# A fused embedding, two-layer mixer and expert kernel: patch loads split by columns instead of by chunks, and two PSUM banks instead of four for the experts' hidden groups

## What was changed

In the embedding stage W1 comes in one load and the patches in two, each with 512 of the 1,024 columns of all six chunks; TensorE finishes one bank after the other, with the six chunks as the inner loop, and reports each bank as it is done. In the expert stage the hidden groups go through banks 2 and 3 by turns instead of banks 2, 3, 6 and 7, so TensorE may start group r once ScalarE has read group r-2 (before: r-4). The ring of four tiles for the plain SiLU output in SBUF is as before.

```diff
-        chunk_in = [k.sem(f"chunk_in{q}") for q in range(KP)]
+        patches_in = [k.sem(f"patches_in{n}") for n in range(2)]
...
-            for q in range(KP):
-                sp.dma_start(w1[:, q, :], dram["tok_W1"][:, q, :]).then_inc(chunk_in[q], 16)
-                sp.dma_start(patches[:, q, :], dram["patches"][:, q, :]).then_inc(chunk_in[q], 16)
+            sp.dma_start(w1[:], dram["tok_W1"]).then_inc(patches_in[0], 16)
+            for n in range(2):
+                sp.dma_start(patches[:, :, 512 * n:512 * n + 512],
+                             dram["patches"][:, :, 512 * n:512 * n + 512]).then_inc(patches_in[n], 16)
...
-            for q in range(KP):
-                pe.wait_ge(chunk_in[q], 32)
-                for n in range(2):
-                    for m in range(DM):
+            for n in range(2):
+                pe.wait_ge(patches_in[n], 16 * (2 - n))
+                for m in range(DM):
+                    for q in range(KP):
                         last = nc.tensor.matmul(ps[:, 2 * n + m, :], w1[:, q, m * P:m * P + P],
                                                 patches[:, q, 512 * n:512 * n + 512],
                                                 start=(q == 0), stop=(q == KP - 1))
-                        if q == KP - 1:
-                            last.then_inc(hid, 1)
+                    last.then_inc(hid, 1)
...
-        H_BANKS = (2, 3, 6, 7)
-        NB = len(H_BANKS)
...
-            eng.wait_ge(hid_ready, NH * e + r + 1 + NB)
+            eng.wait_ge(hid_ready, NH * e + r + 3)
...
-            nc.tensor.sem_inc(hid_ready, NB)
+            nc.tensor.sem_inc(hid_ready, 2)
...
-                        last = split_products(nc, ps[:, H_BANKS[r % NB], 0:HC], (w1h[:, q, cols], w1l[:, q, cols]),
+                        last = split_products(nc, ps[:, 2 + r % 2, 0:HC], (w1h[:, q, cols], w1l[:, q, cols]),
...
-                    nc.scalar.activation(hid[:, r % RING, :], ps[:, H_BANKS[r % NB], 0:HC], ACT.Silu)
-                    nc.scalar.activation(hidh[:, f, cols], ps[:, H_BANKS[r % NB], 0:HC], ACT.Silu).then_inc(hid_ready, 1)
+                    nc.scalar.activation(hid[:, r % RING, :], ps[:, 2 + r % 2, 0:HC], ACT.Silu)
+                    nc.scalar.activation(hidh[:, f, cols], ps[:, 2 + r % 2, 0:HC], ACT.Silu).then_inc(hid_ready, 1)
```

## What the kernel has to compute

```python
# patch embedding: patches (16, 64, 768), W1 (768, 256), W2 (256, 256)
patches = _patchify(x, P)
h = jax.nn.silu(jnp.einsum('blk,kd->bld', patches, W1) + b1)
return jnp.einsum('bld,de->ble', h, W2) + b2
...
# experts: 2,256 rows, each sent to its 2 best of 8 experts, at most 706 rows for one expert
h = jax.nn.silu(jnp.einsum('ech,ehf->ecf', buf, w1))      # w1 (8, 256, 1024)
out_buf = jnp.einsum('ecf,efh->ech', h, w2)               # w2 (8, 1024, 256)
pair_out = out_buf[flat_e, slot] * keep[:, None].astype(x.dtype)
combined = jnp.sum(pair_out.reshape(N, K, H) * k_probs[..., None], axis=1)
return combined.reshape(B, T, H) + x
```

## Baseline

| what | value |
|---|---|
| median of 3 runs | 1266.71 us (1266.2 to 1266.94) |
| the profiled execution: time, span | 1266.2 us, 1264.4 us |
| TensorE busy | 986.6 us, 78% of the span |
| VectorE busy | 809.4 us, 64% |
| ScalarE busy | 554.2 us, 44% |
| GpSimd busy | 520.4 us, 41% |
| mean granted TensorE clock | 0.895 |
| TensorE busy from 950 to 1264 us | 277.15 of 314 us, granted clock 0.95 |

### One profiled run, no edit

One profiled execution on the slowest core, in us unless ns is written; L12 is line 12 of the kernel. 1 busy time (PEld: TensorE's weight loads), 2 busy tenths in 40 slices (PEclk: granted clock), 3 DMA queues, 4 the chain that ended last, 5 costly groups with the idle time before them and its releaser, 6 DMA issues. The chain is left out here.

```text
span 1264.4 us, 18030 instructions
## 1 busy us (share of the span) xinstructions
PE 986.6 (78%) x5374; PEld 778.2 (62%) x5374; DVE 809.4 (64%) x1651; ACT 554.2 (44%) x862; POOL 520.4 (41%) x416
## 2 busy tenths in 40 slices
PE   7959958981675976999999999750532999999996
PEld 3547735661343655666666666540422999999996
DVE  1756865546896425999999999587781444444432
ACT  1338953214675334556555656310101455554441
POOL 7020005421000114455554555163462666667774
PEclk9959978996997897999999999985555999999998
DMA  9315000000000027242524342000335344454322
GB/s 316 139 46 168 0 1 0 1 0 0 1 0 0 26 66 100 39 71 41 75 46 66 59 53 38 1 0 6 125 122 118 79 108 108 110 113 113 90 24 24
DMA packets 58075, 78.84 MB, mean 62 GB/s; under 512 B 9224, under 2 KB 51441, under 8 KB 55601
## 3 DMA queue, kind: packets, MB, share of 16 engines
q1 hardware_dynamic: 48498, 65.28, 22.0%
q0 software_dynamic: 9536, 13.07, 6.0%
HBM read 56.18 MB, written 22.14 MB: 62 GB/s over the span
## 5 line engine op out<-in xcount | busy, mean ns | idle before, releaser
L1254 PE MATMUL ps<-s_exp_and_cauchy,s_value_blocks 128*128 128x282 f32 x576 | 158.4, 412 | 2.6 <-issue 2.6
L1360 DVE TENSOR_REDUCE s_chunk_sums<-s_exp_and_cauchy 128x141 f32<-128x1128 f32 x64 | 152.4, 2382 | 0.0
L1222 POOL TENSOR_TENSOR s_value_blocks<-s_values,s_head_sum 128x1024 f32<-128x1024 f32 x32 | 75.5, 2360 | 156.8 <-PE ps L1286 152.3
L1895 ACT ACTIVATE s_hidden<-ps 128x360 f32<-128x360 f32 x128 | 62.6, 489 | 131.7 <-PE ps L1754 122.9
L1254 PEld LDWEIGHTS ps<-s_exp_and_cauchy,s_value_blocks 128*128 128x128 f32 x576 | 102.2, 189 | 24.7 <-issue 3.2
L1793 POOL TENSOR_TENSOR s_hidden_low<-s_hidden,s_hidden_high 128x360 fp32r<-128x360 f32 x64 | 84.4, 1332 | 68.6 <-ACT s_hidden_high L1896 68.6
L1754 PE MATMUL ps<-s_w_high,s_hidden_low 128*120 128x256 f32 x384 | 107.7, 280 | 0.0
L1754 PE MATMUL ps<-s_w_low,s_hidden_high 128*120 128x256 f32 x384 | 107.5, 280 | 0.0
L1754 PE MATMUL ps<-s_w_high,s_hidden_high 128*120 128x256 f32 x384 | 107.4, 280 | 0.0
L1242 PE MATMUL ps<-qT,s_key_blocks 128*128 (+1 forms) x576 | 83.1, 301 | 9.7 <-POOL s_key_blocks L1213 9.7
L1956 DVE TENSOR_SCALAR s_out<-ps,s_pair_weight 120x256 f32<-120x256 f32 x48 | 23.2, 484 | 104.6 <-PE ps L1754 104.6
(11 more groups left out here) (289 smaller groups left out, 2383.3 us busy)
## 6 DMA issues: line engine op xcount, KB each, us to landing
s_values<-values SPq DMA_DIRECT2D x128, 128.0 KB, 3.9
expert_w<-in_w_dram SPq DMA_DIRECT2D x16, 1024.0 KB, 7.7
expert_rows<-empty_rows SPq DMA_DIRECT2D x8, 731.2 KB, 10.4
s_rows<-expert_rows SPq DMA_DIRECT2D x8, 731.2 KB
patches<-in_patches_dram SPq DMA_DIRECT2D x6, 512.0 KB, 6.9
values<-s_v SPq DMA_DIRECT2D x6, 384.0 KB, 2.5
out_dram<-H SPq DMA_DIRECT2D x6, 384.0 KB, 2.8
s_values<-values SPq DMA_DIRECT2D x128, 16.0 KB, 4.0
```

The source lines that it names most:

```text
L1222: nc.gpsimd.tensor_tensor(vb[:, n, 0:NKC - 1, :], v8[:, slot, 0:NKC - 1, cols], same_head, ALU.mult).then_inc(vb_ready, 1)
L1254: nc.tensor.matmul(o_pw, vb[:, n, j, :], pw[:, n, j, :], start=(j == 0), stop=(j == NKC - 1), skip_group_check=True)
L1360: return nc.vector.tensor_reduce(zs[:, n, cols], pw[:, n, 0:NKC - 1, cols].rearrange("p j l -> p l j"), AX.X, ALU.add)
L1895: nc.scalar.activation(hid[:, r % RING, :], ps[:, H_BANKS[r % NB], 0:HC], ACT.Silu)
```

## On the chip

Change in run time: +1.1%.

The changed kernel takes 1280.62 us (median of 4 executions, 1279.68 to 1280.96) against 1266.45 us before (4 executions): ratio 1.0112, 95% interval 1.0095 to 1.013, so 12 to 16.5 us slower. Its profiled execution has a span of 1278.2 us, 13.8 us more than before.

A forecast was written before the change was run, and what follows sets the result against it. The prediction took TensorE to set the pace in both changed stages. It added 3.8 us for the embedding and 9.6 us for the experts to 1266.7 us, giving 1280 us, range 1272 to 1292.

The forecast's parts named there:

- the second part: Expert stage, two banks instead of four for the hidden groups: about +1.2 us an expert, times 8, +9.6 us.
- the first term: Embedding, new loads and matmul order: second matmul at 34.5 us against 30.7, so +3.8 us.
- The embedding's start: Embedding: TensorE's first bank needs 2.36 MB, so its start moves from 6.03 to about 10.5 us.
- The wait for the rounding of w2: Each expert: ScalarE takes up group 3 late, after rounding w2, so TensorE's group 5 waits 1.4 us.
- The handoff: Expert groups: a bank's round trip about even with 1.98 us for two groups; maybe 0.05 us a group, 0.6 an expert.
- the relief at VectorE: Each expert: TensorE's existing wait of 0.86 us for VectorE is absorbed, as TensorE comes later.
- Eight equal experts: Expert stage: the net cost of about 1.2 us for one expert, multiplied by 8 to +9.6 us.

## Afterwards

### Why the prediction was right, and where its parts were off

**Direction and size.** The forecast was 1280 us, from 3.8 us for the embedding and 9.6 us for the experts; the kernel took 1280.62 us, 14.2 us more than before. The main cause is the second part: with two PSUM banks instead of four for the hidden groups, and nothing else changed, the kernel was 11.8 us slower (9.4 to 13.5). Its trace has 19.5 us of waits of TensorE for ScalarE to leave a bank, 8.2 us of which stand in the place of waits for VectorE that were there before. The rest is the embedding, whose new loads and matmul order alone cost 5.9 us (3.5 to 7.9). The two measured alone make 17.7 us, the trace of the changed kernel 3.0 us ahead of the experts and 10.8 us in them. That the total came within 1 us of the forecast is in part luck: in that trace the first term is smaller than forecast and the second larger.

**The embedding's start.** The forecast summed the measured rate of the loads to the 2.36 MB that TensorE now waits for and came to 10.5 us; it was 11.19 us, and 11.00 us with the embedding changed alone. The second matmul was forecast for 34.5 us from the start, the matmuls' busy time and one SiLU; it started at 34.45. The start came 0.7 us late and the same matmuls took 22.49 us instead of 23.43, which cancelled; that is luck. The delay was still 3.7 us at the start of the next stage and 3.0 us at the first SiLU of the experts. That it reaches the end is shown by the 5.9 us of the embedding changed alone, with an interval clear of zero. That it is the large loads was then shown by a kernel with the same column halves, small loads, and the small matmul that sums the absolute weights two output tiles later. Its median was 1265.21 us against 1265.67 before (interval of the ratio 0.9995 to 1.0069), with three of ten executions at 1277 to 1281 us. Without that shift of the sums the small loads cost 20 us: TensorE came to them before they were ready, stopped for 2.59 us and worked at half the clock from there to the end of the stage.

**The wait for the rounding of w2.** The forecast gave 1.4 us an expert to TensorE's wait for the group that ScalarE takes up after it has rounded w2. The trace shows 1.55 to 1.57 us, in all eight experts. With that rounding cut to 64 of 2,048 columns the two-bank kernel was 13.4 us faster and the waits for ScalarE fell from 19.5 to 7.2 us, so this step is shown. With four banks the same cut gained 7.0 us, by another way: VectorE, whose work on w2 follows the rounding, came earlier to the turned rows. So the rounding's share of what two banks cost is the difference, 6.3 us by the medians (4.1 us by the length of the stage in the traces), and the handoff's is 5.5 us (6.8 us): about half of the loss or more.

**The handoff: the term that was mis-sized.** The forecast called the round trip of a bank even: 0.99 us of matmuls, 0.15 us of latency and 0.84 us of ScalarE, 1.98 us for two groups, and added 0.05 us a group as a guess. In the last expert, where nothing stands between the groups, the trip is 2.24 us. These lines of the changed kernel show it, first ScalarE's reads, then TensorE's first weight load of two groups in a row:

```profile
1242.24 0.47 ACT L1893 ACTIVATE s_hidden<-ps 128x360 f32<-128x360 f32 x1 [0.42 <-PE ps L1754]
...
1243.25 0.47 ACT L1893 ACTIVATE s_hidden<-ps 128x360 f32<-128x360 f32 x1 [0.18 <-PE ps L1754]
...
1244.48 0.47 ACT L1893 ACTIVATE s_hidden<-ps 128x360 f32<-128x360 f32 x1 [0.40 <-PE ps L1754]
...
1245.48 0.47 ACT L1893 ACTIVATE s_hidden<-ps 128x360 f32<-128x360 f32 x1 [0.17 <-PE ps L1754]
...
1243.12 0.19 PEld L1754 LDWEIGHTS ps<-s_xT_high,expert_w_high 128*128 128x128 f32 x1 [0.30 <-ACT s_hidden_high L1894]
...
1244.13 0.19 PEld L1754 LDWEIGHTS ps<-s_xT_high,expert_w_high 128*128 128x128 f32 x1
```

ScalarE leaves the bank 0.84 us after 1242.24, TensorE's weight load for it starts at 1243.12, and ScalarE can read it again only at 1244.48. From the weight load to the read are 1.36 us, where the forecast had 1.14. The group behind it, which doesn't wait, takes the same 1.35 us (1244.13 to 1245.48). The forecast took the distance between two groups, 0.99 us, for the time of one: in an unbroken stream the start of a group lies beside the end of the one before, and at a stop it can't. So TensorE waits 0.23 to 0.32 us at every second group that has no transposes. Over the eight experts these short waits are 7.0 us, where the forecast had 4.8; the long ones are 12.5 instead of 11.2, and the relief at VectorE 8.2 instead of 6.9 (seven waits of 1.17 us in the weight loads, where the forecast had eight of 0.86).

**Eight equal experts: the second slip.** The forecast multiplied one expert's 1.2 us by eight. (Its own terms, 1.4 and 0.6 less 0.86, make 1.14 us, or 9.1 us in all; it rounded up to 9.6.) Seven experts cost 1.1 us each: transposes of the next expert's rows stand after four of their groups and give ScalarE the time that the handoff lacks, and a wait for VectorE of about 1 us is absorbed. The last has neither transposes nor such a wait, and costs 3.4 us between its first and last SiLU. Together 10.8 us in the trace, where 9.6 was forecast; a range of 1272 to 1292 us held both errors.

**The number of banks.** With three banks the kernel took 1267.34 us (ratio 1.0007, 0.9997 to 1.0017), with two 11.8 us more than with four. The Trainium skill (PSUM — Partial Sum Buffer, the summary of rules for kernel authors) says that what reads PSUM while matmuls run should have a bank other than theirs, with a semaphore by bank. All these kernels do that, with two, three and four banks alike, and their times differ by how far TensorE may run ahead of ScalarE.

### What to carry to other kernels

Size a ring of buffers by two things, and not by the mean rate of its consumer: ScalarE needed 0.72 us for every 0.99 us of TensorE, and still two banks cost 11.8 us. The first is the longest thing that the consumer does between two groups: 12.3 of the 19.5 us of waits hung on one operation of 1.9 us per expert, and three banks left 3.5 us of waits for ScalarE in all. The second is the round trip of a buffer, in which one group counts with its own time from the first weight load to the read (1.36 us here) and not with the distance between groups (0.99 us); by itself it cost 5.5 us. Look separately at the copies of the loop body that lack its filler work, such as the last one. And what a wait costs is not its length: take off what would have been waited for elsewhere, here 8.2 of 19.5 us. Starting an engine later by joining its loads costs the delay where that engine sets the pace, but starting it earlier pays only if what it meets next is ready: 1.5 us gained in the embedding turned into 20 us lost behind one small matmul.

### What the runs showed of the hardware that was not expected

In the kernel with column halves and small loads a wait of 2.59 us of TensorE, after it had been busy without a break from 30.0 to 37.8 us, was followed by a granted clock of 0.50 (1.2 instead of 2.4 GHz) to the end of the embedding's matmuls. TensorE was busy for all of the 39.6 us from 40.4 to 80.0 us: the four matmuls of a tile took 2.08 us instead of 1.13. In the kernel before, a stop of 1.31 us ahead of the second matmul left the clock at 1.00, and the same matmuls ran on at 1.00. With the sums two tiles later the stop was gone and the clock stayed at 1.00 to 60 us. The Trainium skill (TensorE: Matmul & The Clock Gate, part 1, "What's actually happening") says that the array's clock is set by how busy it has been recently, at a half or a full level; the fall agrees with that, and the 39.6 us of full work at the half level, after which the granted clock was still 0.52 on the mean from 80 to 110 us, do not. Why the level didn't rise is open.

In the embedding's first product the weight loads follow one another at 0.86 us at first and at 0.43 us from 11.3 us on in the kernel before (from 14.6 us on in the changed one), while the granted clock reads 1.00 in the stretch from 5 to 11 us. So the granted clock in the profile doesn't tell of the first slow stretch, and the distance of equal matmuls does. The slow stretch also varies: the same 48 records took 22.44 to 23.73 us in the traces here, so single traces can differ by 1.3 us in the embedding for that alone.
